# Heads in a pipeline over three images, the norm's scale and shift in the output matrix, new orders in dispatch and mixture, patches in long rows

### What does this kernel compute?

```python
for p, W, b in zip((8, 16, 32), Ws, bs):                 # patches: K = 192, 768, 3072
    outs.append(jnp.einsum('bnk,kd->bnd', extract_patches(images, p), W) + b)
...
# layer 1, attention: 12 heads of 16
q, kv = rope(heads(x @ Wq)), rope(heads(x @ Wkv))
lkv = (kv - mu) * jax.lax.rsqrt(var + EPS) * ln_g + ln_b # mean and variance of each head's 16 values
attn = jax.nn.softmax(q * DH ** -0.5 @ kv.T)             # the last 32 rows see all rows, the others not those 32
out_ctx = merge(attn_ctx @ lkv_ctx) @ Wo_ctx + bo_ctx    # and the same for the last 32 rows with Wo_lat, bo_lat
...
# layer 1, mixture: 8 experts of 384, the best 2 of each row, and a shared one
comb = zeros.at[rows, top_idx].add(top_s)
routed = sum over e of comb[:, e] * ((silu(x @ Wg[e].T) * (x @ Wu[e].T)) @ Wd[e].T)
out = routed + (silu(x @ sg.T) * (x @ su.T)) @ sd.T
```

### Which lines change?

- Patches: the host lays patches and weights out so that each partition's data of a pair of images is one contiguous row, with one transfer for each size. TensorE waits for each size by itself, all 8 x 8 patches come first, and each partition's output rows are neighbours in memory.
- Heads: the step of image b rotates image b+1 tile by tile while it transposes and cuts image b, and ends with the norm and the transposes of image b+2. `rot` has two halves, rings have three slots. The parts are stored in four pieces. ScalarE's square and roots lie between the tiles.
- The norm's scale and shift leave heads: value rows are only centred and scaled by the root, with that product moved from VectorE to GpSimd. Project multiplies Wo by the scale once, and adds the shift's product with Wo to the bias.
- Dispatch: the second product of the shared expert comes ahead of the list products, and VectorE's one-hot work is moved later in each image.
- Mixture: chunks of 256 slots instead of 384, 72 instead of 51; rings of four instead of three, gathers three chunks ahead instead of two; the second product of a chunk comes after the first products and transposes of the next.

```diff
@@ phase_patches
-        JOBS = []
-        for img in range(2):
-            JOBS += [(0, img, (0, 1)), (0, img, (2, 3)), (0, img, (4, 5)), (0, img, (6,)), (1, img, (0, 1))]
+        JOBS = [(0, img, tiles) for img in range(2) for tiles in ((0, 1), (2, 3), (4, 5), (6,))]
+        JOBS += [(1, img, (0, 1)) for img in range(2)]
         JOBS += [(2, 0, (0,))]
...
+            for size, (weight, _) in enumerate(buffers):
+                sp.dma_start(weight[:].rearrange("p c d -> p (c d)"), inp[f"L0_tok_W{size}"]).then_inc(weights_in[size], 16)
+                load(0, 0, size)
...
-            pe.wait_ge(weights_in, 16 * 9)
...
-                    pe.wait_ge(patches_in[half], i * 96 + 96)
...
+                        if j in (0, 8, NJ - 1):
+                            pe.wait_ge(weights_in[size], 16)
+                            pe.wait_ge(patches_in[half][size], i * 16 + 16)
@@ phase_heads, tensor
+            def project(b, t, a, r, first):
+                if t == 0:
+                    pe.wait_ge(xT_ready, b * NB_X + NB_X)
+                if not first or t >= RING:
+                    pe.wait_ge(turned, b * NT + (t - RING + 1))
+                for k in range(DC):
+                    last = pe.matmul(psum[0:r, 5 + t % RING, 0:NQ], xnT[:, k, a:a + r], w[:, k, :],
+                                     start=(k == 0), stop=(k == 1))
+                last.then_inc(qk_full, 1)
...
+            def step(b, half, following=2):
                 for t, a, r in TILES:
+                    if following:
+                        project(b + 1, t, a, r, False)
+                    for j in due(t):
+                        turn_back(b, half, j)
+                if following > 1:
+                    turn_rows(b + 2)
@@ phase_heads, vector
+            def step(b, half, following=2):
...
+                dve.wait_ge(v_ready, b)
                 dve.tensor_tensor(by_tile(cen[:]), kv, wide(mean[:]), ALU.subtract).then_inc(cen_ready, 1)
...
+                for t, _, n in TILES:
+                    if following:
+                        turn(b + 1, t, n, False)
+                    for j in due(t):
+                        remainder(b, j)
+                    if t == VAR:
+                        dve.wait_ge(sq_ready, b + 1)
+                        dve.tensor_reduce(var[:], square[:], AX_X, ALU.add).then_inc(var_ready, 1)
+                    if t == ROOT:
+                        dve.wait_ge(vstd_ready, b + 1)
+                        dve.reciprocal(vrstd[:], vstd[:]).then_inc(vrstd_ready, 1)
+                if following > 1:
+                    normalize(b + 2)
...
-                dve.tensor_tensor(cen[:], cen[:], vrstd[:].unsqueeze(2).to_broadcast([128, NH, DH]), ALU.mult) \
-                    .then_inc(v_step, 1)
...
-                dve.tensor_tensor(square[:], cen[:], g, ALU.mult).then_inc(v_ready, 1)
-                dve.wait_ge(v_ready, b * 2 + 1)
-                dve.tensor_tensor(v_out[:, :, 0:DH], square[:], z, ALU.add).then_inc(v_ready, 1)
@@ phase_heads, gpsimd, at the end of a step
+                pool.wait_ge(vrstd_ready, b + 1)
+                pool.wait_ge(v_stored, b * 32)
+                pool.tensor_tensor(v_out[:, :, 0:DH], cen[:], vrstd[:].unsqueeze(2).to_broadcast([128, NH, DH]),
+                                   ALU.mult).then_inc(v_ready, 1)
@@ phase_project
+            dve.tensor_scalar(wo_g[:], wo[:], gain[:, 0:1], None, ALU.mult).then_inc(wo_ready, 1)
+            dve.wait_ge(shift_full, 1)
+            dve.tensor_tensor(bias[:], psum[:, 5:7, 0:D], bias[:], ALU.add).then_inc(bias_ready, 1)
@@ phase_dispatch, tensor
                 shared_up(pe, b)
+                shared_down(pe, b)
                 pe.wait_ge(hot_ready, b + 1)
                 for k in range(NK):
                     mm = pe.matmul(LISTS, hot_lo[:, k, :], hot_hi[:, k, :], start=False, stop=False,
                                    skip_group_check=True)
                 mm.then_inc(hot_used, 1)
-                shared_down(pe, b)
@@ phase_mixture
-WS = 384
+WS = 256
-NCH = 51
+NCH = 72
...
-    RING = 3
+    RING = 4
+    AHEAD = RING - 1
...
-        hT = sb("mx_hT", [128, FC, WS])
+        hT = sb("mx_hT", [128, 2, FC, WS])
...
-                    pool.wait_ge(gathered[(r + 2) % RING], (i + (r + 2) // RING) * GATHER)
-                    gather(c + 2, (r + 2) % RING, again)
+                    pool.wait_ge(gathered[(r + AHEAD) % RING], (i + (r + AHEAD) // RING) * GATHER)
+                    gather(c + AHEAD, (r + AHEAD) % RING, again)
                 scatter(c, r)
...
-                down(c, r)
+                if before:
+                    down(c - 1, (r - 1) % RING)
```

More of the change, by code:

```diff
@@ L85, in phase_patches @@
         o32 = sb("tok_o32", [98, 2, D])
-        weights_in = sem("tok_weights_in")
+        weights_in = [sem(f"tok_weights_in{size}") for size in range(3)]
         cls_in, cls_out = sem("tok_cls_in"), sem("tok_cls_out")
-        patches_in = [sem("tok_patches_in0"), sem("tok_patches_in1")]
+        biases_in = sem("tok_biases_in")
+        patches_in = [[sem(f"tok_patches_in{half}_{size}") for size in range(3)] for half in range(2)]
         patches_used = [sem("tok_patches_used0"), sem("tok_patches_used1")]
@@ L119, in _, with load @@
         def _(sp):
[L120 to L123, removed]
+            def load(pair, half, size):
+                patches = buffers[size][1][:, half].rearrange("p c i n -> p (c i n)")
+                sp.dma_start(patches, inp[f"x{PATCH[size][0]}"][bass.ds(pair, 1)].rearrange("a p n -> p (a n)")) \
+                    .then_inc(patches_in[half][size], 16)
+            for size, (weight, _) in enumerate(buffers):
+                sp.dma_start(weight[:].rearrange("p c d -> p (c d)"), inp[f"L0_tok_W{size}"]).then_inc(weights_in[size], 16)
+                load(0, 0, size)
+            for size in range(3):
+                load(1, 1, size)
+            with sp.Fori(1, PAIRS // 2) as i:
                 for half in range(2):
-                    first = i * 4 + half * 2
                     sp.wait_ge(patches_used[half], i)
[L128 to L134, removed]
+                    for size in range(3):
+                        load(i * 2 + half, half, size)
         @block.gpsimd
@@ L190, in _ @@
                 for k in range(2):
-                    act.dma_start(bias[:, size, k, :], spread(inp[f"L0_tok_b{size}"], 128)).then_inc(weights_in, 16)
+                    act.dma_start(bias[:, size, k, :], spread(inp[f"L0_tok_b{size}"], 128)).then_inc(biases_in, 16)
             with act.Fori(0, PAIRS // 2) as i:
@@ L197, in _ @@
                         rows = h_img[bass.ds(first + img, 1), :, :].rearrange("b n d -> (b n) d")
-                        act.wait_ge(rows_ready, done + 5 * (img + 1))
-                        act.dma_start(rows[1:785, :].rearrange("(t p) d -> p t d", t=7),
+                        act.wait_ge(rows_ready, done + 4 * (img + 1))
+                        act.dma_start(rows[1:785, :].rearrange("(p t) d -> p t d", t=7),
                                       o8[:, half, img]).then_inc(rows_out[half], 16)
-                        act.dma_start(rows[785:981, :].rearrange("(t p) d -> p t d", t=2),
+                    for img in range(2):
+                        rows = h_img[bass.ds(first + img, 1), :, :].rearrange("b n d -> (b n) d")
+                        act.wait_ge(rows_ready, done + 9 + img)
+                        act.dma_start(rows[785:981, :].rearrange("(p t) d -> p t d", t=2),
                                       o16[:, half, img]).then_inc(rows_out[half], 16)
@@ L1248, in phase_heads @@
     NB_X, NB_R = DC * 3, QC * 3
+    RING = 3
     with ExitStack() as ctx:
@@ L1289, in phase_heads, with due @@
         p2_ready, p3_ready = sem("hd_p2_ready"), sem("hd_p3_ready")
[L1290 to L1293, removed]
-        NT = KT + 1
-        kv = rot[:, :, D:NQ].rearrange("p t (h d) -> p t h d", h=HEADS)
+        v_mean, v_scaled, cen_ready = sem("hd_v_mean"), sem("hd_v_scaled"), sem("hd_cen_ready")
+        sq_ready, var_ready = sem("hd_sq_ready"), sem("hd_var_ready")
+        vstd_ready, vrstd_ready = sem("hd_vstd_ready"), sem("hd_vrstd_ready")
+        v_ready = sem("hd_v_ready")
+        parts_out, v_stored = [sem(f"hd_parts_out{q}") for q in range(QC)], sem("hd_v_stored")
+        NT = KT + 1
+        SETUP = 8
+        def due(t):
+            return range(min(t * 3 // 2, NB_R), min((t + 1) * 3 // 2, NB_R))
+        assert sum(len(due(t)) for t in range(NT)) == NB_R
+        VAR, ROOT = 3, 5
         by_tile = lambda a: a.rearrange("p (t h) d -> p t h d", t=NT)
@@ L1303, in _, with load @@
         def _(sp):
+            def load(b):
+                src = image(y, b)
+                sp.dma_start(rows[:, 0:KT, :], src[0:KT * 128].rearrange("(t p) d -> p t d", p=128)).then_inc(rows_in, 16)
+                sp.dma_start(rows[0:REST, KT, :], src[KT * 128:SEQ]).then_inc(rows_in, 16)
+            sp.wait_ge(set_up, SETUP)
+            load(0)
```

(203 more changed lines are left out.)

163 lines of the change are left out of this document (67 added, 96 removed).

### What does the profiler show before the change?

How to read it: one execution, slowest core, us unless ns; L and a number is a source line. 1 busy time by engine, 2 the same in 40 slices (tenths; PEclk the granted TensorE clock), 3 DMA queues, 4 the chain that set the end, 5 groups by cost and what they waited for, 6 DMA issues and landing times. The chain is left out here.

```text
span 4769.2 us, 72519 instructions
## 1 busy us (share of the span) xinstructions
PE 4025.9 (84%) x23602; PEld 2445.1 (51%) x23602; DVE 2567.2 (54%) x4294; ACT 1426.7 (30%) x2827; POOL 1185.1 (25%) x1344
## 2 busy tenths in 40 slices
PE   7799777699999996554899999999958588798986
PEld 6688555466666674332233333333327466565554
DVE  1376369832222322776777778777824544344442
ACT  0122110011111111323377777777741111111110
POOL 0122010034444442334000000000013200177775
PEclk9899897799999998676799999999977699899998
DMA  8222110123322232333432332422339211266665
GB/s 192 58 59 57 40 36 27 47 54 65 72 60 57 57 61 57 97 102 111 55 63 46 56 58 46 68 46 46 50 89 262 69 30 37 67 136 132 130 132 127
DMA packets 359343, 364.35 MB, mean 76 GB/s; under 512 B 67732, under 2 KB 317363, under 8 KB 359071
## 3 DMA queue, kind: packets, MB, share of 16 engines
q1 hardware_dynamic: 271951, 270.90, 24.1%
q0 software_dynamic: 59616, 71.19, 8.8%
q10 hardware_dynamic: 27632, 20.14, 1.4%
HBM read 243.40 MB, written 124.41 MB: 77 GB/s over the span
## 5 line engine op out<-in xcount | busy, mean ns | idle before, releaser
L1859 DVE TENSOR_REDUCE at_mx<-psum 128x1 f32<-128x998 f32 (+1 forms) x768 | 886.3, 1192 | 251.8 <-PE psum L1684 251.4
L1814 ACT ACTIVATE at_p<-psum 128x512 f32<-128x512 f32 (+3 forms) x1536 | 851.6, 588 | 292.9 <-PE psum L1758 263.3
L1684 PE MATMUL psum<-at_k,at_q 96*128 96x512 bf16 (+3 forms) x1536 | 473.3, 391 | 75.9 <-DMA at_k<-qk_parts 38.6
L1758 PE MATMUL psum<-at_q,at_k 99*128 99x512 bf16 (+3 forms) x1536 | 519.7, 381 | 19.8 <-issue 14.8
L1744 PE MATMUL psum<-at_p,at_v 128*32 128x486 f32 (+3 forms) x3072 | 405.2, 600 | 1.0 <-ACT at_p L1814 0.7
L1758 PEld LDWEIGHTS psum<-at_q,at_k 99*128 99x128 bf16 (+1 forms) x1536 | 155.1, 102 | 422.5 <-ACT at_p L1814 268.8
L1171 DVE TENSOR_TENSOR ex_hT<-ex_silu,psum 128x384 f32<-128x384 f32 (+1 forms) x288 | 147.5, 512 | 414.8 <-ACT ex_silu L1140 270.1
L1140 ACT ACTIVATE ex_silu<-psum 128x384 f32<-128x384 f32 (+1 forms) x288 | 131.8, 458 | 774.3 <-PE psum L1084 644.5
L1664 POOL DMA_DIRECT2D o_parts<-at_o x24 | 12.9, 539 | 1241.1 <-DVE at_mx L1859 1049.9
L1106 PE MATMUL psum<-ex_wd,ex_hT 128*128 128x192 f32 (+1 forms) x1728 | 291.5, 327 | 0.0
L1684 PEld LDWEIGHTS psum<-at_k,at_q 96*128 96x128 bf16 (+1 forms) x1536 | 151.8, 105 | 237.2 <-DVE at_mx L1859 63.9
(11 more groups left out here) (355 smaller groups left out, 6801.8 us busy)
## 6 DMA issues: line engine op xcount, KB each, us to landing
qk_parts<-hd_parts SPq DMA_DIRECT2D x8, 2317.5 KB
at_k<-qk_parts SPq DMA_DIRECT2D x144, 128.8 KB, 6.4
at_q<-qk_parts SPq DMA_DIRECT2D x144, 124.8 KB, 6.5
mx_wd<-in_e_dT SPq DMA_DIRECT2D x51, 288.0 KB
tok_p<-in_x SPq DMA_DIRECT2D x24, 588.0 KB, 8.4
o_parts<-at_o POOLq DMA_DIRECT2D x24, 515.0 KB
pr_op<-o_parts SPq DMA_DIRECT2D x8, 1545.0 KB
pr_recip<-recips SPq DMA_DIRECT2D x32, 386.2 KB
```

Of the source, the lines that this page charges most:

```text
L1684: mm = pe.matmul(psum[0:ctx_rows[t], 3 + 2 * ((PRO + n) % 2) + k, 0:w], Q[v][0:R6, j * 1024 + 128 * t:j * 1024 + 128 * t + ctx_rows[t]], K ...
L1758: pe.matmul(psum[0:n, i % RING, 0:w], K[u][:, j, 128 * t:128 * t + n], Q[u][:, j * 1024 + at:j * 1024 + at + w], start=True, stop=True).th ...
L1814: act.activation(P[0:n, c % 2, j, 0:w], psum[0:n, i % RING, 0:w], ACT.Exp).then_inc(exp_ready, 1)
L1859: dve.tensor_reduce(mx[0:ctx_rows[t], j * CT + t:j * CT + t + 1], pair(n)[0:ctx_rows[t], 0:CTX], AX_X, ALU.max).then_inc(s_free, 1)
```

### How fast was the old version?

| | |
|---|---|
| median of three runs | 4778.28 us (4773.52 to 4785.28) |
| profiled execution, own time | 4771.16 us |
| profiled execution, span of the trace | 4769.2 us |
| busy in the span | TensorE 4025.9 us (84%), VectorE 2567.2 (54%), ScalarE 1426.7 (30%), GpSimd 1185.1 (25%) |

### What was predicted before the run?

Each phase was taken to have its own bound and the phases to add up: -75 - 18 - 20 + 5 + 4 = -104, from 4778 to about 4674 us. Range 4625 to 4725 us; faster 0.93, same 0.03, slower 0.04.

### Faster or slower?

New time over old: 0.9718, so faster.

| | before | after |
|---|---|---|
| median | 4776.21 us (4773.52 to 4785.28) | 4642.98 us (4631.3 to 4654.99) |
| ratio | | 0.9718, 95% interval 0.969 to 0.9746 |
| span of the profiled execution | 4769.2 us | 4653.2 us |

The account below looks back on a forecast made before the run.

Parts of the forecast that it names:

- Heads, forecast -75: In heads, three images at once, three passes off VectorE: 36 to 37 us an image; about 75 us gained.
- Dispatch, forecast -20: In dispatch, second product first hides the list products' 27.8 us wait; VectorE's later work returns some; about 20 us less.
- Patches, forecast -18: In patches, waiting only for the smallest size leaves some 10 of 34.2 us, few more at the largest; about 18 less.
- Mixture, forecast +5: In mixture, GpSimd bounds: a chunk falls from 11.34 to about 8.1 us, 72 take 583 against 578; about 5 us lost.
- The way in which the forecast saw the kernel end slower: In mixture, waiting scatters and 41% more weight traffic bring a chunk to 9.8 us: 122 us more, about 4790; slower 0.04.
- Project, forecast +4: In project, the phase's new products add about 4 us.

### Why was the prediction right, and where its sizes were off?

The forecast was 4674 us, a gain of 104; measured were 4643 us, a gain of 133. The main cause is what the forecast named: heads, where three images in flight fill the waits inside one image. From the load of the cosine table to the attention's first product heads fell from 417.4 to 332.8 us. With heads done one image at a time again, but scale and shift still gone from it, it took 401.6 us and the whole 4707 us: the pipeline, with the product that it moved to GpSimd, is 69 of those 85 us, the two passes dropped from VectorE 16. The second cause is dispatch, 46 us, and there the forecast's size was wrong. That the total came so near is in part luck: in the traces heads, dispatch and mixture came out 42 us better than forecast, patches and project 17 us worse.

- **Heads, forecast -75, measured -84.6 us.** The forecast gave 36 to 37 us an image, with VectorE busy near 28; it took 34.7 (35.5 in the middle steps), with VectorE busy 27.9. The rest it named is there too: VectorE is idle 6.8 us of an image, and where a step ends TensorE waits some 10 us for the norm of the image after the next. By its own 36 to 37 us, seven images give 67 to 74 us; how the eighth and the first fill bring that to 75 it did not work out.
- **Dispatch, forecast -20, measured -45.6 us. This is the step that failed.** The list products make each expert's list of rows out of one-hot matrices. The forecast counted their wait for these (27.8 us in eight images) and took off some 8 for VectorE's later work. It left out what the wait did to the clock. Behind the wait, 3.5 us without a product in each image, the list products ran at a granted clock of 0.50 (1.2 GHz) in the image looked at. With dispatch's old orders put back the 18 list products of an image took 3.5 to 4.3 us and the phase 328.2 us; with TensorE's new order alone, and so no wait ahead of them, they took 2.20 and the phase 281.9. Of these 46.3 us the wait (26.4 us with the old orders) and the slow list products (14.7) make 41. The Trainium skill ("TensorE: Matmul & The Clock Gate", Part 1: The HAM clock gate) says that the throttled state is the default and activity releases it; the trace agrees, 0.50 behind the wait and 1.00 in a whole image after. Another 8.8 us, also not in the sum, are what is left between the kernel before and the one with the old orders (337.0 to 328.2); they are put down to the shorter one-hots that smaller chunks bring, as longer ones, for chunks of 384 slots, made dispatch 5 us longer than in the kernel after. VectorE's moved one-hots cost 9.5 us (291.4 against 281.9), near the forecast's 8.
- **Patches, forecast -18, measured -12.1 us.** TensorE's start came 22.9 us sooner (34.2 to 11.3), about as forecast, but its end only 12.2 sooner (14.5 to 17.5 in five other traces with the same code). The forecast looked for a stop at the largest patches' data; the stop came from the biases, whose loads landed at 30.8 us and held VectorE's sums, and with them TensorE's banks, for 8 us. With those loads left out TensorE did not stop, and its last patch product came 14 us sooner than in the kernel after, 9 to 12 sooner than in the five others.
- **Mixture, forecast +5, measured -1.6 us.** Right in its mechanism: GpSimd issues a gather or scatter after the other, and one gather and one scatter less make a chunk 8.12 us instead of 11.34. With chunks of 384 in the new order a chunk took 11.32 us, so the deeper ring and the delayed product give nothing while GpSimd is full. The way in which the forecast saw the kernel end slower, chunks of 9.8 us by waiting scatters, did not come: the weight traffic rose (156 against 128 GB/s in mixture), but GpSimd waited only 0.3 us in all for a scatter to land. (The 4790 us named for that case do not add up: 122 on 4674 are 4796.)
- **Project, forecast +4, measured +15.5 us** up to the shared expert's first product. It stays open: with project's old code and no scale and shift at all, the main part took 244.4 us, against 244.7 to 254.2 with them and 238.6 before. Part of it shows as VectorE's waits for the phase's own stores to land, 60.6 us against 46.4 before; what makes them land later was not tried. One execution of each is too few for so small a difference.

### What carries over to other kernels?

When an engine waits in every turn of a loop, price the wait with the clock behind it: the same 18 products took up to twice as long behind a 3.3 us wait, so moving one independent product into the gap gave 46.3 us where the wait itself was 26.4. A pipeline over independent items is worth the idle time of the fullest engine that it fills, here 7.5 of the 9.0 us by which it shortened an image. Dropping two passes of that engine without the pipeline made its work 3.7 us less an image, but the image only 1.9 us shorter. When a kernel starts on its first load sooner, look for what is loaded beside it: six small bias loads became the thing that TensorE waited for.

### What was not expected of the hardware?

A product moved from VectorE to GpSimd did not leave VectorE free. Groups of the norm's last pass in heads, before and after, and of the moved product:

```profile
L1235 DVE TENSOR_SCALAR hd_xn<-hd_rows,hd_mv,hd_rstd 128x192 f32<-128x192 f32 (+1 forms) x72 | 21.5, 373 | 0.3
```

```profile
L1237 DVE TENSOR_SCALAR hd_xn<-hd_rows,hd_mv,hd_rstd 128x192 f32<-128x192 f32 (+1 forms) x72 | 31.0, 500 | 0.3
L1392 POOL TENSOR_TENSOR hd_v_out<-hd_cen,hd_vrstd 128x1728 f32<-128x1728 f32 x8 | 25.0, 3121 | 0.0
```

In the timeline of the kernel after the two meet in six of the eight images, as in this one:

```profile
1960.06 3.12 POOL L1392 TENSOR_TENSOR hd_v_out<-hd_cen,hd_vrstd 128x1728 f32<-128x1728 f32 x1
1961.34 4.28 DVE L1237 TENSOR_SCALAR hd_xn<-hd_rows,hd_mv,hd_rstd 128x192 f32<-128x192 f32 x9
```

VectorE's nine passes take 4.28 us here, and took 2.68 before. The first of the nine lasts 1967 ns and ends at 1963.30, just behind the end of GpSimd's product at 1963.18; the other eight take some 0.37 us each. So it is in all six of these images (1926 to 1983 ns). In the first two images the passes do not meet the product and take 2.68 us. With heads one image at a time and the product back on VectorE, all 72 passes took 361 to 381 ns. The scaling of the means, a small pass of the same operation, met GpSimd's product once, in the last image: it took 2.35 us instead of 0.22, and ended at 2140.62 behind the product's end at 2140.55. Of the 15.7 us that the product had cost VectorE in eight images, 9.5 came back as a stall in the nine passes. The Trainium skill ("SBUF — State Buffer", SBUF: two separate sides) describes a port pair that VectorE and GpSimd share by an exclusive lock; this trace agrees in that VectorE's pass stands until GpSimd's has ended.

Not every VectorE instruction stands so. In heads of the same trace 61 subtractions of the bf16 cut (`hd_left`, 96x512, one input in PSUM) ran beside some instruction of GpSimd and took 675 to 689 ns; the three that did not took 677 to 687.
